# Paired rows of x, earlier first products and a stacked output for batch 0 in a one-core token tower

**Trace summary.** One profiled execution on the slowest core, in us unless ns is written; L12 is line 12 of the kernel. 1 busy time (PEld: TensorE's weight loads), 2 busy tenths in 40 slices (PEclk: granted clock), 3 DMA queues, 4 the chain that ended last, 5 costly groups with the idle time before them and its releaser, 6 DMA issues.

```text
span 99.8 us, 2000 instructions
## 1 busy us (share of the span) xinstructions
PE 88.6 (89%) x625; PEld 47.6 (48%) x625; DVE 57.4 (58%) x121; ACT 53.9 (54%) x91; POOL 40.9 (41%) x65
## 2 busy tenths in 40 slices
PE   5979999976999599997999999679889997999980
PEld 1346544433434354643664333134578326778770
DVE  2005203035507689999768877999898427049260
ACT  0403004047729990896798999779876341531400
POOL 3000099677079999300005999998600000000000
PEclk9999999999999999999999999999999999999996
DMA  1999999999999993000002999999986566005004
GB/s 32 191 203 198 208 189 194 205 259 177 268 296 269 199 205 56 0 3 0 3 0 79 308 317 309 319 322 313 319 282 224 171 207 210 7 0 108 7 0 105
DMA packets 19977, 16.87 MB, mean 169 GB/s; under 512 B 5771, under 2 KB 18766, under 8 KB 19966
## 3 DMA queue, kind: packets, MB, share of 16 engines
q1 hardware_dynamic: 16198, 11.02, 48.1%
q0 software_dynamic: 2016, 4.88, 16.3%
q10 hardware_dynamic: 1752, 0.84, 4.8%
HBM read 7.82 MB, written 0.52 MB: 84 GB/s over the span
## 4 chain that ended last, share of the span: by engine, by line
PE 41%; DVE 15%; DMA 13%; ACT 13%; issue 7%; POOLq 6%; POOL 3%; DVEq 0%
DMA cst<-shape_constants 9%; PE ps L683 7%; POOLq L308 6%; PE ps L826 5%; DMA rid<-in_L_ffn_route_id 4%; PE ps L714 3%; PE ps L845 3%; PE ps L869 3%; PE ps L753 2%; PE ps L791 2%; PE ps L797 2%; DVE onehott L1023 2%; DVE xs L1078 2%; PE ps L835 2%; PE ps L708 2%
## 5 line engine op out<-in xcount | busy, mean ns | idle before, releaser
L364 POOL DMA_DIRECT2D wsel<-wexp x32 | 17.2, 539 | 13.4 <-ACT wexp L410 12.7
L624 PE MATMUL ps<-xs,weff 128*128 128x512 f32 x32 | 14.5, 595 | 0.0
L341 POOL TENSOR_TENSOR wrn<-wrn,wsh 128x512 f32<-128x512 f32 x8 | 11.8, 1477 | 1.0 <-DMA wrn<-in_L_ffn_Wr 0.4
L875 PE MATMUL ps<-warm 128*128 128x512 bf16 x36 | 10.8, 456 | 1.2 <-DVE warm L979 1.2
L624 PEld LDWEIGHTS ps<-xs,weff 128*128 128x128 f32 x32 | 5.8, 190 | 6.3 <-issue 6.1
L826 PE MATMUL ps<-wsel,xs 128*32 128x128 f32 x256 | 8.0, 274 | 0.4 <-ACT xs L522 0.3
L526 ACT ACTIVATE xs<-ps 128x512 f32<-128x512 f32 x8 | 4.7, 595 | 5.9 <-PE ps L826 5.9
L683 PE MATMUL ps<-xn,w_conv 64*128 64x512 f32 x32 | 7.4, 600 | 0.1
L826 PEld LDWEIGHTS ps<-wsel,xs 128*32 128x32 f32 x256 | 6.7, 110 | 1.2 <-ACT xs L522 0.5
L875 PEld LDWEIGHTS ps<-warm 128*128 128x128 bf16 x36 | 4.0, 113 | 6.5 <-issue 3.1
L423 ACT ACTIVATE tok<-ps 64x512 f32<-64x512 f32 x3 | 3.1, 1023 | 6.1 <-PE ps L624 6.1
(11 more groups left out here) (153 smaller groups left out, 174.1 us busy)
## 6 DMA issues: line engine op xcount, KB each, us to landing
wsel<-wexp SPq DMA_DIRECT2D x32, 128.0 KB, 3.4
wsel<-wexp POOLq DMA_DIRECT2D x32, 128.0 KB, 4.2
xs<-in_x SPq DMA_DIRECT2D x7, 512.0 KB, 10.9
wrn<-in_L_ffn_Wr SPq DMA_DIRECT2D x4, 512.0 KB, 10.2
xs<-in_x ACTq DMA_DIRECT2D x1, 512.0 KB, 7.3
out_tokens<-xs SPq DMA_DIRECT2D x4, 128.0 KB, 2.1
taps<-in_L_attn_conv_k POOLq DMA_DIRECT2D x1, 256.0 KB, 9.0
cst<-shape_constants POOLq DMA_DIRECT2D x1, 160.0 KB, 9.0
```

The costliest lines, as they stand in the source:

```text
L341: pool.tensor_tensor(wrn[:, l, e:e + 4, :], wrn[:, l, e:e + 4, :], bc(wsh[:, l:l + 1, :], [HID, 4, HID]), ALU.add).then_inc(s_pre, 1)
L364: pool.dma_start(wsel[:, g:g + 1, :, :], wexp[:, bass.ds(picked[g], 1), :, :]).then_inc(s_selp[g // 32][g // 16 % 2], 16)
L624: last = mm(half(ps[b][0], k), weff[:, q, :, :], xs[:, b, 8 * k:8 * k + 8, V * q:V * q + V], start=q == 0, stop=q == 3)
L875: mm(bank, warm[:, 0:128], warm[:, :], start=True, stop=True)
```

**Old kernel.**

| | before |
|---|---|
| median of 3 runs, us | 101.52 (101.52 to 101.61) |
| profiled execution, its time, us | 101.56 |
| its span, us | 99.8 |
| TensorE busy | 88.6 us (89%) |
| VectorE busy | 57.4 us (58%) |
| ScalarE busy | 53.9 us (54%) |
| GpSimd busy | 40.9 us (41%) |
| DMA packets | 19,977, 16.87 MB, mean 169 GB/s |
| granted TensorE clock, mean | 0.992 |

**Task.**

```python
h = tok(x, W)                       # pad, patches, rfft, @ W.T
h = h + mamba(layernorm(h))         # in-projection, conv, softplus(delta), scan, gate, out-projection
h = h + ffn(layernorm(h))
def ffn(x):
    h = relu(flat @ Wi.T + bi)
    for l in range(2):
        shared = h @ Ws[l, 0].T + bs[l, 0]
        routed = h @ Wr[l, e].T + br[l, e]      # e = expert of the token's group, 16 experts, 64 groups
        h = relu(shared + routed + h)
    return h @ Wo.T + bo
```

**Change tried.** x is loaded by pairs of rows, each pair with a DMA and a semaphore of its own, so a run is 512 bytes instead of 1,024; the fourth experts' load moves behind the last x. VectorE copies the feed-forward weights ahead of the route masks, ScalarE copies expert group 0, and TensorE makes the first products ahead of the expert transposes. Batch 0's output is one product per half into 64 partitions of one bank, to which VectorE adds bias and z in one operation; the sum is then turned to rows and ScalarE copies it. ScalarE also copies batch 1's z.

```diff
+        def load_pairs(queue, b, k, h, g):
+
+            queue.dma_start(xs[CH * h:CH * h + CH, b, 8 * k:8 * k + 8, 2 * V * g:2 * V * g + 2 * V],
+                            x_v[b, h, :, 8 * k:8 * k + 8, 2 * V * g:2 * V * g + 2 * V]).then_inc(ld[f"s_x{b}{k}{'ab'[g]}"], 16)
...
             def load_x(b, k):
-                for h in range(2):
-                    sp.dma_start(xs[CH * h:CH * h + CH, b, 8 * k:8 * k + 8, :], x_v[b, h, :, 8 * k:8 * k + 8, :]
-                                 ).then_inc(ld[f"s_x{b}{k}"], 16)
...
+                for g in range(2):
+                    for h in range(2):
+                        load_pairs(sp, b, k, h, g)
...
-            sp.dma_start(xs[0:CH, 0, 0:8, :], x_v[0, 0, :, 0:8, :]).then_inc(ld["s_x00"], 16)
-            for h in range(2):
-                sp.dma_start(xs[CH * h:CH * h + CH, 0, 8:16, :], x_v[0, h, :, 8:16, :]).then_inc(ld["s_x01"], 16)
+            for g in range(2):
+                load_pairs(sp, 0, 0, 0, g)
+            load_x(0, 1)
...
-            for k in range(1, 4):
+            for k in range(1, 3):
                 load_experts(k)
-                if k < 3:
-                    picked.update(routes(sp_groups[4 * k:4 * k + 4]))
+                if k == 1:
+                    picked.update(routes(sp_groups[4:8]))
...
             load_x(1, 1)
...
-            picked.update(routes(sp_groups[12:32]))
...
+            load_experts(3)
+            picked.update(routes(sp_groups[8:32]))
+            sp.wait_ge(s_exv, 1)
+            sp.wait_ge(s_exa, 7)
...
+            sp.wait_ge(s_oc, 1)
+            for c in range(2):
+                sp.dma_start(out[0, HL * c:HL * c + HL, :].rearrange("(i p) o -> p i o", i=4),
+                             half(slot(0, K2), 0).rearrange("p (i c o) -> p c i o", c=2, o=DM)[:, c]).then_inc(s_out, 16)
+            for c in range(2):
+                sp.wait_ge(s_oc, 2 + c)
+                sp.dma_start(out[1, HL * c:HL * c + HL, :].rearrange("(i p) o -> p i o", i=4),
+                             half(slot(1, K0), c)[:, 0:4 * DM].rearrange("p (i o) -> p i o", o=DM)).then_inc(s_out, 16)
+            sp.wait_ge(s_out, 64)
...
-            pool.wait_ge(ld["s_x00"], 32)
+            for g in "ab":
+                pool.wait_ge(ld[f"s_x00{g}"], 32)
...
+            for k in range(2):
+                load("s_ffnw", boc[DM * k:DM * k + DM, :], bo.rearrange("(p a) -> p a", a=1))
...
-            act.dma_start(xs[CH:128, 0, 0:8, :], x_v[0, 1, :, 0:8, :]).then_inc(ld["s_x00"], 16)
+            for g in range(2):
+                load_pairs(act, 0, 0, 1, g)
...
-            def z_copied():
-
-                act.wait_ge(s_zr, 1)
-                act.activation(half(cr[0], 0), z_of(0), ACT.Copy).then_inc(s_zc, 1)
+            def z_copied(b):
+
+                act.wait_ge(s_zr, b + 1)
+                act.activation(half(cr[b], 0), z_of(b), ACT.Copy).then_inc(s_zc, 1)
...
+            def out_copied():
+
+                act.wait_ge(s_or, 1)
+                act.activation(half(slot(0, K2), 0), half(ps[0][1], 0), ACT.Copy).then_inc(s_oc, 1)
...
             softplus(0, 0)
+            experts(0)
             experts(1)
             decay(0, 1)
...
             square2(1)
             rstd2(1)
+            z_copied(1)
             relu_in(1, 0)
             relu_in(1, 1)
             relu(1, 0, 0)
             relu(1, 1, 0)
+            out_copied()
             relu(1, 0, 1)
...
-                pe.wait_ge(ld[f"s_x{b}{k}"], 32)
                 for q in rows:
+                    if q % 2 == 0:
+                        pe.wait_ge(ld[f"s_x{b}{k}{'ab'[q // 2]}"], 32)
                     last = mm(half(ps[b][0], k), weff[:, q, :, :], xs[:, b, 8 * k:8 * k + 8, V * q:V * q + V],
...
-            def rows_of_z(b):
-
-                pe.wait_ge(s_zc, b + 1)
+            def rows_of_z():
+
+                pe.wait_ge(s_zc, 2)
                 pe.wait_ge(s_t2c, 2)
-                to = half(ps[0][1], b)
+                to = half(ps[0][1], 1)
                 for i in range(4):
-                    last = nc.tensor.transpose(to[:, 128 * i:128 * i + 128], half(cr[b], 0)[:, 128 * i:128 * i + 128], ident)
+                    last = nc.tensor.transpose(to[:, 128 * i:128 * i + 128], half(cr[1], 0)[:, 128 * i:128 * i + 128], ident)
...
+            def ffn_out_stacked():
+
+                for c in range(2):
+                    pe.wait_ge(s_t2c, c + 1)
+                    last = mm(half(ps[0][0], 0)[64 * c:64 * c + 64, :], woT[:, :], half(slot(0, K3), c), start=True, stop=True)
+                last.then_inc(s_fo, 1)
+
+            def rows_of_out():
+
+                pe.wait_ge(s_fz, 1)
+                to = half(ps[0][1], 0)
+                for i in range(4):
+                    last = nc.tensor.transpose(to[:, 128 * i:128 * i + 128], resid[0][:, 128 * i:128 * i + 128], ident)
+                last.then_inc(s_or, 1)
...
                 if k == 2:
-                    pe.wait_ge(s_exv, 1)
+                    pe.wait_ge(s_exa, 1)
...
             ffn_weights()
             delta(0, 1)
             delta(0, 0)
+            first_in(0)
             experts(0)
-            first_in(0)
             experts(1)
...
             variance2(1)
             z_closed(1)
             ffn_turn(0, 1, 1)
-            ffn_out(0, 0)
             ffn_in(1)
             ffn_bias(1, 0, 0)
-            ffn_out(0, 1)
             ffn_bias(1, 1, 0)
+            ffn_out_stacked()
             ffn_layer(1, 0, 0)
-            rows_of_z(0)
+            rows_of_z()
             ffn_layer(1, 1, 0)
-            rows_of_z(1)
+            rows_of_out()
...
-            def z_copied():
-
-                dve.wait_ge(s_zr, 2)
-                v.tensor_copy(half(cr[1], 0), z_of(1)).then_inc(s_zc, 1)
...
-            def residual(b):
-
-                dve.wait_ge(ld["s_ffnw"], 32)
-                dve.wait_ge(s_rs, b + 1)
-                v.tensor_tensor(resid[b][:, :].rearrange("p (i o) -> p i o", o=DM), half(ps[0][1], b).rearrange("p (i o) -> p i o", o=DM),
+            def out_stacked():
+
+                dve.wait_ge(ld["s_ffnw"], 64)
+                dve.wait_ge(s_fo, 1)
+                v.scalar_tensor_tensor(resid[0][:, :], half(ps[0][0], 0), boc[:, 0:1], half(cr[0], 0), ALU.add, ALU.add).then_inc(s_fz, 1)
+
+            def residual():
+
+                dve.wait_ge(s_rs, 1)
+                v.tensor_tensor(resid[1][:, :].rearrange("p (i o) -> p i o", o=DM), half(ps[0][1], 1).rearrange("p (i o) -> p i o", o=DM),
...
             attn_weights()
             out_weights()
             delta_weights()
+            ffn_weights()
             routes()
-            ffn_weights()
-            experts(0)
             first_in(0, 0)
             first_in(0, 1)
             steps_sum(0, 1)
...
             ffn_copy(0, 0, 1)
-            z_copied()
+            norm2(1)
             ffn_copy(0, 1, 1)
-            norm2(1)
-            residual(0)
-            out_rows(0, 0)
-            out_rows(0, 1)
-            residual(1)
+            out_stacked()
+            residual()
...
-            out_rows(1, 0)
-            out_rows(1, 1)
+            out_rows(0)
+            out_rows(1)
```

More of the change, by code:

```diff
@@ L93, in tower @@
         bob = sb("bob", [128, DM])
+        boc = sb("boc", [128, 1])
         onecol = sb("onecol", [128, 1])
@@ L184, in half @@
             return ap[:, HL * c:min(HL * c + HL, n)]
-        names_load = ["s_const", "s_tokw", "s_attw", "s_attv", "s_convw", "s_wio", "s_bias", "s_ffnw", "s_route", "s_dft", "s_x00", "s_x01",
-                      "s_x10", "s_x11", "s_xl0", "s_xl1", "s_ln1c", "s_cb", "s_rid", "s_ws", "s_wr0", "s_wr1", "s_wr2", "s_wr3"]
+        names_load = ["s_const", "s_tokw", "s_attw", "s_attv", "s_convw", "s_wio", "s_bias", "s_ffnw", "s_route", "s_dft", "s_x00a", "s_x00b", "s_x01a", "s_x01b",
+                      "s_x10a", "s_x10b", "s_x11a", "s_x11b", "s_xl0", "s_xl1", "s_ln1c", "s_cb", "s_rid", "s_ws", "s_wr0", "s_wr1", "s_wr2", "s_wr3"]
         ld = {n: sem(n) for n in names_load}
@@ L215, in tower @@
         s_bparts = sem("s_bparts")
+        s_fo, s_fz, s_or = sem("s_fo"), sem("s_fz"), sem("s_or")
         s_sel = [[sem(f"s_sel{b}{c}") for c in range(2)] for b in range(B)]
@@ L288, in _ @@
                 sp.dma_start(xlast[CH * h:CH * h + CH, 1, :], x[1, :, T - 1, :]).then_inc(ld["s_xl1"], 16)
-            picked.update(routes(sp_groups[12:32]))
-            sp.wait_ge(s_exv, 2)
-            sp.wait_ge(s_exa, 6)
+            load_experts(3)
+            picked.update(routes(sp_groups[8:32]))
+            sp.wait_ge(s_exv, 1)
+            sp.wait_ge(s_exa, 7)
             for g in sp_groups:
                 sp.dma_start(wsel[:, g:g + 1, :, :], wexp[:, bass.ds(picked[g], 1), :, :]).then_inc(s_sel[g // 32][g // 16 % 2], 16)
[L294 to L300, removed]
+            sp.wait_ge(s_oc, 1)
[7 more added lines that the diff above has]
+            sp.wait_ge(s_out, 64)
         @block.gpsimd
@@ L360, in _ @@
```

(48 more changed lines are left out.)

**After the run.** The kernel now needs 2.4% less time.

| | before | after |
|---|---|---|
| time, us | 101.56 (median; 101.52 to 101.61, 4 runs) | 99.06 and 99.15 (median of all four: 100.99) |
| ratio to before, 95% interval | | 0.9758 (0.9735 to 0.9782) |
| span of the profiled execution, us | 99.8 | 97.3 |
| TensorE / VectorE / ScalarE / GpSimd busy, us | 88.6 / 57.4 / 53.9 / 40.9 | 86.8 / 55.9 / 55.3 / 43.6 |
| DMA packets | 19,977 | 24,265 |

Some executions, of the kernel before too on other chips, take 1.5 to 4% longer (after: 102.83 and 103.21 in two of four); the ratios leave them out, and from a profile of such an execution only durations and the order of events are read here.

The account below looks back on a forecast made before the run. Chains through TensorE, not bandwidth, were taken to bound the kernel where the change acts: 101.52 less 1.1 (middle) and 1.0 (end), with 0 for the start, gives 99.4, taken as 99.6 us for extra packets and issues; range 98.8 to 100.9.

Parts of the forecast that it names:

- The middle: Before the expert transposes: weight copies ahead of the cast and first products earlier end TensorE's 1.13 us idle; 1.1 us saved.
- The end: Batch 1's norm2 and batch 0's output: ffn_in 0.9 us earlier, less TensorE and VectorE work, partly overlapping; 1.0 us saved.
- VectorE's lateness at the copy of the last turns: Near the end: small adds and a residual on VectorE held the copy at 90.85 back by about 0.4 us.
- The start: Loads of x up to the first convolution: TensorE does not wait for x, so sooner x buys nothing; 0 us.
- The risk on the slow side: Before the convolution: doubled x packets delay the constants by over 2.2 us, time near 101.8 us; chance of slower 0.07.
- more packets and issues: Whole kernel: allowance for extra packets and issues, raising the forecast from 99.4 to 99.6 us.

**Why the prediction was right but for its start.**

**The main cause of the outcome** is two waits taken off the chain, not the faster loads. In the middle TensorE no longer idles behind VectorE's woT copy and the cast ahead of it: from the first convolution to batch 1's first token products it took 9.78 us instead of 11.12, 1.34 less. With this order and the moved load undone the kernel took 0.9917 of before, against 0.9787 for the kernel after on the same chip, which is 1.3 us (the intervals, 0.9865 to 0.9969 and 0.9698 to 0.9876, still overlap a little, and the trace gives the same size). At the end norm2 no longer stands behind two copies: ffn_in of batch 1 came 0.82 us sooner against the products before it, and with the whole end undone the kernel took 0.9863. With x loaded by pairs and nothing else changed it took 0.9997.

**"The middle: 1.1 us."** Right in mechanism, and near in size: TensorE's idle time of 1.13 us went, the trace shows 1.34, and 0.86 at batch 1's centering. What the forecast left out is a collision of VectorE with GpSimd, which adds the shared weights to the experts'. Before, the adds were over at 40.81 us, ahead of VectorE's four multiplies, which took 0.69 to 0.75 us each; only the onehott cast and a scan were stretched beneath them (2.21 and 2.00 us, against 1.22 each after, though adds ran there too). After, the multiplies come earlier, from 38.78 us: one took 1.48 us beneath adds that ran before too, and one of two SBUF operands 1.64 us instead of 0.69, beneath the last two adds. These waited for the experts' load that had been moved behind x, and ran from 41.43 to 44.45 us. VectorE is then what TensorE waits for: 0.99 us instead of 0.51, the 0.48 that was lost. With the middle order undone but the load left behind x, two multiplies in a row fell on the last two adds (3.3 us instead of 1.4), TensorE idled 2.21 us, and the kernel took 1.0062 (1.0013 to 1.0111); putting that load back as well brought it to 0.9917 (0.9865 to 0.9969). With the new order kept, putting the load back did not help (0.9874, 0.9765 to 0.9983, against 0.9787, 0.9698 to 0.9876): the adds then ran to 44.21 us, and three multiplies fell beneath them. How much of the 0.48 is the moved load's and how much the earlier multiplies', no run separates.

These lines are of the kernel before:

```profile
28.44 12.37 POOL L341 TENSOR_TENSOR wrn<-wrn,wsh 128x512 f32<-128x512 f32 x8 [0.44 <-DMA wrn<-in_L_ffn_Wr]
```

```profile
42.03 0.74 DVE L1100 SCALAR_TENSOR_TENSOR xs<-xs,bdt 128x512 f32<-128x512 f32 x1
```

And these of the kernel after: the VectorE operation of one PSUM and one SBUF input (L1111) keeps its length beneath GpSimd's adds, the multiplies of SBUF inputs (L1137, L1144) do so only between 39.70 and 41.43 us, where no add runs.

```profile
28.81 10.89 POOL L355 TENSOR_TENSOR wrn<-wrn,wsh 128x512 f32<-128x512 f32 x6 [1.01 <-DMA wrn<-in_L_ffn_Wr]
41.43 3.02 POOL L355 TENSOR_TENSOR wrn<-wrn,wsh 128x512 f32<-128x512 f32 x2 [1.72 <-DMA wrn<-in_L_ffn_Wr]
```

```profile
36.39 0.73 DVE L1111 SCALAR_TENSOR_TENSOR xs<-ps,nbdt,xs 128x512 f32<-128x512 f32 x1
...
38.78 1.48 DVE L1137 SCALAR_TENSOR_TENSOR xs<-xs,bdt 128x512 f32<-128x512 f32 x1
40.29 0.69 DVE L1144 TENSOR_TENSOR xs<-xs 128x512 f32<-128x512 f32 x1
...
41.68 1.64 DVE L1144 TENSOR_TENSOR xs<-xs 128x512 f32<-128x512 f32 x1
```

The Trainium skill, page "SBUF — State Buffer", section "Who interferes with whom", says that a VectorE instruction with two SBUF inputs contends with a GpSimd instruction that reads SBUF. It says that one with at most one SBUF input does not, outside the modes that use both port pairs. The trace agrees for the multiplies (0.69 alone, 1.64 beneath adds) and for the operation with one PSUM input (0.73 to 0.75 either way). Not every operation of two SBUF inputs was stretched: a scan took 1.22 us at 35.26 us, while the adds ran.

**"The end: 1.0 us, of it 0.9 by an earlier norm2."** Right: 0.95 in the trace, 0.82 of it ahead of ffn_in. Of the rest, the stacked product itself gave only 0.08. VectorE's lateness at the copy of the last turns, forecast as 0.4 us, was 0.24 and did go, but from ffn_in to the second layer it took 7.14 us instead of 7.22, so little came of it.

**"The start: 0", because TensorE does not wait for x.** This is the step that failed as a reading of the profile: the first convolution came 0.70 us sooner, at 24.75 us, and the lead begins with the token-weight products, at 5.82 instead of 6.62 us. I had looked only at whether TensorE waits for x. It did not, but it waited 0.56 us for the token weights, whose loads are issued from 0.75 us on, ahead of and beside those of x; I had not counted that wait. The pairs are not shown to be what ended it: over eleven profiles these products began between 5.82 and 6.73 us, with pairs (5.82, 5.86, 5.91, 6.07, 6.08, 6.20, 6.70, 6.73) and with 1,024-byte runs (5.86, 6.62, 6.68) alike. Why they vary stays open, so that these 0.70 us came in the profiled execution is in part luck. Pairs alone, put into the kernel before, took 0.9997 (0.9941 to 1.0054) of it, and their early convolution shrank from 0.66 to 0.23 us at the wait for woT. What the new middle adds is that an early start is no longer absorbed there; from the convolution on it took 9.77 or 9.78 us to batch 1's first token products in every profile with the new order, whether it began at 24.75 or at 25.43. When x came in whole rows, an early start ended in a wait of 1.05 us for the second half of x in one execution, of 102.32 us; another of that kernel took 99.63, so a use of the pairs is not shown.

**The risk on the slow side** (constants held back by more x packets) did not come: the constants were there at 23.90 instead of 24.45 us, with the DMA share at 1.14 instead of 1.07. They did take part of the lead: the normalised input was ready at 24.24 instead of 25.30 us, 1.06 sooner, but TensorE had idled 1.45 us for the constants and still had their product and three warm-up products to do, so the convolution came only 0.70 sooner.

The time forecast, 99.6 us, lies 0.5 above the 99.1 measured. The start's 0.70 was missing, and so was nearly 0.2 that the forecast had added for more packets and issues, a loss that no run shows; the middle gave 0.24 less than forecast and the end 0.05. Part of why the total came so close is that these misses offset each other.

**What to carry to other kernels.**

A small weight copy that a bottleneck engine waits for belongs ahead of any large copy on the same engine; look for such an idle time behind a wait that names a tiny tile. It also absorbs gains made ahead of it, so remove it before judging those. When a load is moved back, ask what the engine that it feeds will now run beside: here GpSimd's late adds fell on VectorE's SBUF-only operations.

**What the hardware showed beyond expectation.**

In one execution of the kernel after (100.69 us against 99.27 for the fastest of that kernel on the chip) TensorE idled 1.15 us ahead of batch 1's centering, and the granted clock of the next stretch fell. The first line has the busy times of TensorE, its weight loads, VectorE, ScalarE and GpSimd from 45 to 50 us, then the granted clock, the DMA share and GB/s; the others are its timeline:

```profile
45.00:50.00 5.00, 4.93 (x16) 2.70 (x13) 2.92 (x6) 2.62 (x6) 0.00 (x0) 0.66 0.00 0
```

```profile
44.79 1.08 PE L688 MATMUL ps<-tok,cst 128*64 128x512 f32 x4 [1.15 <-DVE tok L1072]
...
46.74 1.92 PE L695 MATMUL ps<-xs,cst 128*128 128x512 f32 x2
```

A mean of 0.66 is a mix of the full 2.4 GHz and 1.2 GHz; the product that took 1.13 us in the other execution took 1.92, and 1.42 us were lost up to the second convolution (7.27 instead of 5.85). With the middle order undone the idle time there was 2.21 us and the clock from 46 to 51 us also 0.66. Over the eleven profiles, the four in which TensorE idled 1.15, 1.60, 1.68 and 2.21 us ahead of this centering took 7.12 to 7.27 us from it to the second convolution, and the seven in which it idled 1.07 us or less took 5.85 or 5.86. So the collision costs twice in some executions: once as VectorE's time, and again as TensorE's clock. With the middle order undone and the load left behind x, six of nine executions had a mean granted clock of 0.976 to 0.983 and took about 1.1 us longer (102.35 to 102.94) than the three at 1.00 (101.44 to 101.65). The three are still about 2.4 us above the 99.1 of the kernel after, which ran on another chip.

The length of x's runs did not show in the rate: the stretch from 2 to 12 us moved 196 GB/s with 512-byte runs and 197 with 1,024-byte runs.
